# Unequal parts of the sequences in a GRU, and the new state's shares by parts

**Profile.** How to read it: one execution, slowest core, us unless ns; L and a number is a source line. 1 busy time by engine, 2 the same in 40 slices (tenths; PEclk the granted TensorE clock), 3 DMA queues, 4 the chain that set the end, 5 groups by cost and what they waited for, 6 DMA issues and landing times.

```text
span 330.8 us, 10616 instructions; the slowest of 8 cores (328.0 to 330.8 us)
## 1 busy us (share of the span) xinstructions
PE 318.3 (96%) x3746; PEld 210.7 (64%) x3746; DVE 230.3 (70%) x1418; ACT 245.5 (74%) x1207; POOL 95.9 (29%) x110
## 2 busy tenths in 40 slices
PE   8899999999999999999999999999999999999994
PEld 5766666666666666666666666666666666666662
DVE  2566777677777777677767777777767776777764
ACT  4577777777777777777777777777777777777764
POOL 5423323233232232332323323223233232332200
PEclk9999999999999999999999999999999999999999
DMA  4100010000000000001000000000000000100000
GB/s 90 34 20 24 18 27 19 24 26 20 27 21 22 26 19 26 25 18 27 19 26 24 19 27 20 24 26 18 26 25 18 26 18 27 28 16 26 19 2 4
DMA packets 4197, 7.82 MB, mean 24 GB/s; under 512 B 2288, under 2 KB 2544, under 8 KB 4144
## 3 DMA queue, kind: packets, MB, share of 16 engines
q0 software_dynamic: 3200, 6.56, 7.3%
q1 hardware_dynamic: 800, 0.57, 0.9%
q10 hardware_dynamic: 144, 0.00, 0.0%
HBM read 7.10 MB, written 0.03 MB: 22 GB/s over the span
## 4 chain that ended last, share of the span: by engine, by line
PE 81%; DVE 10%; ACT 5%; issue 2%; DMA 1%; ACTq 0%; DVEq 0%
PE bank L310 50%; PE bank L297 27%; DVE bank L494 5%; ACT gated L429 4%; PE bank L312 3%; DVE bank L497 3%; DVE zh L503 2%; DMA items_sb<-items 1%; PE bank L305 0%; ACT L451 0%; ACT bank L419 0%; ACT z L432 0%; ACT bank L418 0%; ACT bank L420 0%; ACT bank L435 0%
## 5 line engine op out<-in xcount | busy, mean ns | idle before, releaser
L266 POOL DMA_INDIRECT x<-emb,row x100 | 94.5, 945 | 213.5 <-DVE bank L497 206.3
L494 DVE TENSOR_TENSOR_SCAN bank<-gated,bank 128x64 f32<-128x64 f32 x200 | 59.1, 296 | 93.9 <-ACT gated L429 93.5
L297 PE MATMUL bank<-xT,W_sb 128*128 128x256 f32 x288 | 100.7, 431 | 0.0
L429 ACT ACTIVATE gated<-bank 128x32 f32<-128x32 f32 x200 | 40.3, 201 | 65.6 <-PE bank L312 64.9
L310 PE MATMUL bank<-h,U_sb 128*64 128x64 f32 x796 | 88.6, 234 | 0.0
L312 PE MATMUL bank<-h,U_sb 128*64 128x64 f32 x796 | 88.6, 234 | 0.0
L310 PEld LDWEIGHTS bank<-zh,U_sb 128*64 128x64 f32 x398 | 38.0, 134 | 68.0 <-DVE zh L503 34.7
L507 DVE SCALAR_TENSOR_TENSOR nzc<-z,bank 128x32 f32<-128x32 f32 x398 | 72.9, 189 | 0.0
L435 ACT ACTIVATE bank<-bank 128x32 f32<-128x32 f32 x398 | 71.7, 183 | 0.2 <-DVE bank L494 0.2
L310 PE MATMUL bank<-zh,U_sb 128*64 128x64 f32 x398 | 65.4, 246 | 6.5 <-DVE zh L503 1.5
L312 PE MATMUL bank<-zh,U_sb 128*64 128x64 f32 x398 | 65.4, 246 | 0.0
(11 more groups left out here) (56 smaller groups left out, 249.8 us busy)
## 6 DMA issues: line engine op xcount, KB each, us to landing
x<-emb,row POOLq DMA_INDIRECT x100, 2.5
W_sb<-W SPq DMA_DIRECT2D x1, 192.0 KB, 3.8
U_sb<-U SPq DMA_DIRECT2D x1, 192.0 KB
items_sb<-items SPq DMA_DIRECT2D x1, 50.0 KB, 2.0
Wout_sb<-Wout SPq DMA_DIRECT2D x1, 50.0 KB
bout_sb<-bout SPq DMA_DIRECT2D x1, 50.0 KB
probs_out<-probs SPq DMA_DIRECT2D x1, 25.0 KB, 1.8
both<-b_both ACTq DMA_DIRECT2D x1, 3.0 KB, 2.1
```

The costliest lines, as they stand in the source:

```text
L266: pool.indirect_dma_start(x[:, q, :], None, emb, bass.IndirectOffsetOnAxis(row[:, q:q + 1], 0)).then_inc(s_x[q % GATHERS], 16)
L297: return pe.matmul(cols, gate(W_sb, n), xT[g % 2][:, :], start=False, stop=False, skip_group_check=True)
L429: act.activation(half(r, 0), half(step_cols(r_bank, t), 0), ACT.Sigmoid).then_inc(s_r_and_share, 1)
L494: dve.tensor_tensor_scan(scanned(t, 0), pairs(gated, 0), pairs(cand_step(t), 0), 0.0, ALU.mult, ALU.add).then_inc(s_pre, 1)
```

**Starting point.**

| | before |
|---|---|
| time, median of 3 | 332.33 us (332.26 to 333.55) |
| profiled execution | 332.62 us, span of its slowest core 330.8 us |
| spans of the cores | 328.0 to 330.8 us |
| granted TensorE clock | 0.996 to 1.000 |
| PE busy | 318.3 us (96%) |
| ACT busy | 245.5 us (74%) |
| DVE busy | 230.3 us (70%) |
| POOL busy | 95.9 us (29%) |

**Reference program.**

```
x = emb[items]                       # [512, 200, 128]
for t in range(200):
    gx = x[:, t] @ W + b_i;  gh = h @ U + b_r
    z  = sigmoid(gx_z + gh_z)
    r  = sigmoid(gx_r + gh_r)
    hh = tanh(gx_h + r * gh_h)
    h  = z * h + (1 - z) * hh        # kept where the item is 0
out = softmax(h @ Wout + bout)       # 100 classes
```

**Patch.** The first part becomes 40 sequences and the second 24, on all of ScalarE's and VectorE's work in parts. The reset share of nzc and the candidate share of h are issued in these two parts, each after its own part of nzc or h. The gathers are released by the second tanh of a step instead of its second scan, and gathers 4 to 7 wait for gathers 0 to 3.

```
--- before.py
+++ after.py
@@ -35,6 +35,7 @@
 WARM_GAP = 3
 PINNED = 1.0e30
 HALVES = 2
+FIRST = 40
 
 
 def gru(nc: bass.Bass, items, emb, W, U, b_both, Wout, bout, out):
@@ -90,7 +91,7 @@
         nzc = sb("nzc", [P, SEQS])
         z = sb("z", [P, SEQS])
         gated = sb("gated", [P, 2 * SEQS])
-        scanned_early = sb("scanned_early", [P, SEQS])
+        scanned_early = sb("scanned_early", [P, 2 * (SEQS - FIRST)])
         r = gated[:, 1::2]
         exps = sb("exps", [SEQS, CLASSES])
         probs = sb("probs", [SEQS, CLASSES])
@@ -102,9 +103,10 @@
 
         r_bank, z_bank, c_bank = bank[0:2], bank[2:4], bank[4:6]
 
-        scanned_first = bank[6][:, 0:SEQS]
-        HALF = SEQS // HALVES
-        assert SEQS == HALVES * HALF and HALVES == 2
+        scanned_first = bank[6][:, 0:2 * FIRST]
+        assert HALVES == 2 and 0 < FIRST < SEQS
+        part = [slice(0, FIRST), slice(FIRST, SEQS)]
+        part_pairs = [slice(0, 2 * FIRST), slice(2 * FIRST, 2 * SEQS)]
         warm = bank[7][:, COLS:2 * COLS]
         logits = bank[6][0:SEQS, 0:CLASSES]
         turned = bank[7][:, 0:COLS]
@@ -142,11 +144,11 @@
 
         def half(tensor, i):
 
-            return tensor[:, i * HALF:(i + 1) * HALF]
+            return tensor[:, part[i]]
 
         def pairs(tensor, i):
 
-            return tensor[:, i * 2 * HALF:(i + 1) * 2 * HALF]
+            return tensor[:, part_pairs[i]]
 
         def scanned(t, i):
 
@@ -257,10 +259,12 @@
             for q in range(TILES):
                 if q >= GATHERS:
                     pool.wait_ge(s_x[q % GATHERS], q // GATHERS * 16)
+                elif q >= SINGLES:
+                    pool.wait_ge(s_x[q - SINGLES], 16)
                 if q == AT_ONCE:
                     pool.wait_ge(s_turned, 1)
                 elif q >= SINGLES:
-                    pool.wait_ge(s_pre, HALVES * (gather_after(q) + 1))
+                    pool.wait_ge(s_tanh, HALVES * gather_after(q) + 2)
                 if q == FIRST_ROWS:
                     pool.wait_ge(s_row, 2 * ROW_STEPS)
                 pool.indirect_dma_start(x[:, q, :], None, emb, bass.IndirectOffsetOnAxis(row[:, q:q + 1], 0)
@@ -319,10 +323,14 @@
 
             def new_share(t):
 
+                pe.wait_ge(s_shares, SHARES * t - 1)
+                by_columns(half(step_cols(r_bank, t), 0), minus_U[:, :], half(nzc, 0), False, True)
                 pe.wait_ge(s_shares, SHARES * t)
-                by_columns(step_cols(r_bank, t), minus_U[:, :], nzc[:, :], False, True).then_inc(s_reset, 1)
+                by_columns(half(step_cols(r_bank, t), 1), minus_U[:, :], half(nzc, 1), False, True).then_inc(s_reset, 1)
+                pe.wait_ge(s_h, HALVES * t - 1)
+                by_columns(half(cand_h_step(t), 0), gate(U_sb, 2), half(h, 0), False, True)
                 pe.wait_ge(s_h, HALVES * t)
-                by_columns(cand_h_step(t), gate(U_sb, 2), h[:, :], False, True).then_inc(s_r_and_share, 1)
+                by_columns(half(cand_h_step(t), 1), gate(U_sb, 2), half(h, 1), False, True).then_inc(s_r_and_share, 1)
                 by_columns(step_cols(z_bank, t), gate(U_sb, 0), h[:, :], False, True).then_inc(s_update, 1)
 
             def write_banks(banks, pieces):
```

**Forecast.** The prediction took the kernel as bound by its recurrence, 200 serial steps of 1.58 us. Terms 0.006 - 0.015 - 0.035 gave about -0.04 us a step, counted as 0.035, 7 us in 200: 325.5 us, range 321.5 to 331.5.

**Outcome.** New time over old: 1.0124, so slower.

The changed kernel takes 336.91 us (336.01 to 337.40, 4 runs) against 332.32 us: a ratio of 1.0124, 95% interval 1.0100 to 1.0148. It is slower. The cores don't agree on it.

The account below looks back on a forecast made before the run.

Parts of the forecast that it names:

- The chain sigmoid, scans, tanh, nzc, reset matmuls sets the step: The recurrence: 200 serial steps of 1.58 us, each bound by this chain; the change shortens it by about 0.04 us.
- The unequal parts bring about 0.01 us: ScalarE and VectorE: first sigmoid 0.006 us longer, last tanh and last nzc together about 0.015 shorter, scans even.
- The main term: TensorE's reset share: 24 columns instead of 64 wait for the last nzc, so the last pass ends some 0.035 us earlier.
- The update sigmoid has little slack: Side path after the second half of h: its sigmoid ends just as the first tanh starts; gain counted as 0.035 us.
- the way to a slower time, 338 us: If short matmuls cost as much as full ones, sums come 0.05 us later, update sigmoid sets the tanh; slower: chance 0.12.
- The later release of the gathers is off the path: GpSimd's gathers: their later release and new waits cost nothing, as the rows are fetched steps ahead.
- The step that failed: TensorE: eight added short matmuls with weight loads a step, given no cost in the sum, only in the slower case.

**Why the prediction was right about the step and wrong about the time.**

The main cause of the measured outcome: the matmul instructions that the split adds (3746 become 5338 in the trace) make the signals of TensorE (the rises of its semaphores) on four of the eight cores come late in the steps with a gather. With such matmuls alone, on zeros, added to the kernel before, it took 414.2 us instead of 332.9, its held-up cores 406 to 415 us and its free ones 330. With the unequal parts alone and no added matmuls it took 330.5 us. In the changed kernel itself core 5 loses 0.12 us in each of about 93 steps with a gather, some 11 us, against a gain of 0.04 us in each of 200 steps. What is late is the rise of TensorE's semaphore: 0.36 us after the start of the last reset matmul in a step with a gather, 0.24 in one without.

- *The chain sigmoid, scans, tanh, nzc, reset matmuls sets the step, and the change shortens it by about 0.04 us.* Right. On cores 0 to 3 the step went from 1.58 to 1.54 us and the span from 328.0 to 329.4 down to 321.3 to 321.9 us. Had all cores done so, the time would be near the forecast of 325.5.
- *The unequal parts bring about 0.01 us.* Right: alone they gave 330.5 us instead of 332.9, and a step 0.005 us shorter on the free cores and 0.010 on the others. (The 0.006 us that it counts for 8 more columns of the first sigmoid is 0.0075 by its own two durations, 0.20 us for 32 columns and 0.23 for 64; the sum stays at 0.04.)
- *The main term is that only 24 columns instead of 64 follow the last nzc, so that the last pass ends 0.035 us earlier at 1 ns a column.* The size came out, 0.032 us, by some luck: the working is another. With the parts alone and with the whole change the last nzc ends at the same 1.134 us after the first sigmoid, and the next sigmoid comes at 1.571 and 1.539 us. From the start of the last pass to that sigmoid only 0.005 us is gained (0.268 to 0.263 us). The other 0.026 us come from its start: the two passes of 64 columns that follow the wait for nzc start 0.106 us apart, the two of 24 columns, which follow those of the first part, 0.058 us. Splitting in equal parts gave a step of 1.555 us.
- *The update sigmoid has little slack, and on the way to a slower time, 338 us, it comes 0.05 us late and sets the tanh.* It does come late, on all cores: with the parts alone it starts 0.33 us after the first sigmoid, with the whole change 0.38, and it ends at 0.61, where the first tanh starts (0.60). But this costs next to nothing: the first nzc starts at 0.82 us in both kernels. For the 338 us the prediction gives no sum.
- *The later release of the gathers is off the path.* True by itself: alone in the kernel before it made no difference (ratio 0.9987, 0.9969 to 1.0006). But the gathers are on the path through what they do to TensorE's signals. With the split in, the place of the gather decides between 337 us (second tanh), 365 (second part of h), 390 (first tanh) and 413 (second scan, where it was before). So this part of the change took off most of the damage that the split does.
- *The step that failed* is the price of the extra matmuls. The prediction put it at nothing in its sum, and even in its way to a slower time counted only their own time on TensorE, in each step and on all cores. The time, 336.9 us, came out close to the 338 us of that way, but by luck: cores 0 to 3 have those late update sums and still gain their 7 us. What was missing is a hold-up on half of the cores, in every second step: 0.12 us in a step with a gather on the slowest core. In the kernel before a step takes 1.58 us with a gather and without, so none of its rows shows the term.
- The prediction also read one core's step as that of all eight. Before, they differed by 2.8 us; after, by 12.9.

What stays open is the way on which the signals are held up. Shown are its conditions: a step with a gather, enough matmul instructions with their weight loads around it, and, for all but a small part, one half of the chip, which was cores 4 to 7 on one chip and 0 to 3 on the other. No kernel leaves the gathers out, and nothing tells GpSimd's work on a gather from the transfer that it starts. That the matmuls start on time while their semaphores rise late puts the hold-up between the two; that a queue there drains slowly during a gather is argued, not shown.

The recording itself is a rival cause that isn't ruled out, and the traces speak for a link. They hold fewer semaphore rises on one half of the chip, in every kernel the half that is held up on that chip: in the changed kernel 4582 to 4694 records on each of cores 4 to 7 against 5336 to 5347 on each of the others. In the kernel before, where no core is held up, it is 4741 to 4879 on cores 0 to 3 against 5349 to 5352, and the missing ones go with the gathers: of some 140 rises by ScalarE and VectorE that fall 1.0 to 1.2 us after the start of a gather, core 3 has none in its trace and core 6 has all. So on that half a gather disturbs the records even where it costs no time. All executions here were recorded ones, each with its cores' spans and clocks, so it isn't known whether the kernel is held up without the recording. The Trainium skill (NOTIFIC — the notification-queue block, section 7.1) says that the block that takes in the engines' records holds back its producers rather than lose a record inside. Whether that happened here no run can tell.

**What to carry to other kernels.**

A split of matmuls that wins a few hundredths of a microsecond on a chain of waits also adds instructions, and these can have a price that their own duration doesn't show. Where TensorE's stream is dense and GpSimd issues gathers, look at all cores, as one core's rows don't stand for eight, and compare the steps with a gather with those without; a gain on the undisturbed cores is lost if the slowest is the metric. A cheap test is to add the same number of idle matmuls to the kernel as it is, before the dependences are rebuilt.

**What the runs showed of the hardware.**

- In steps with a gather (0.94 us on GpSimd) what waits for TensorE on other engines came late by up to 1 us, on four cores of eight, with no change of the clock (0.98 to 1.00) and with the matmuls starting on time; their semaphores rose late (0.36 us after the last reset matmul's start instead of 0.24 in the changed kernel), and the waiting engine started 0.02 us after the rise with a gather and without. With the gathers released by the second scan, it started 0.47 us after the gather's end, both in the split kernel (153.66 against 153.19) and in that with extra matmuls (104.83 against 104.36). That is no general distance: it was 0.57 us in the changed kernel, and with half of the extra matmuls the engine started 0.29 us ahead of the gather's end.
- With the gathers released by the second scan it sets in steeply with the number of matmul instructions: at 3746 in 330 us nothing, at 4542 a hold-up of 0.23 us, at 5338 one of about 1 us.
- The half of the chip that is held up could be told in a kernel that isn't: its traces lacked some 10% of the semaphore rises (about 4810 against 5350 in the kernel before), most of them 0.6 to 1.4 us after the start of a gather.
- A pair of matmuls of 24 columns with its two weight loads can take as long in the stream as one of 64: in the averaged steps the two passes of the last reset part start 0.058 us apart, and so do those of the update sum in the kernel before. Behind a wait those of 64 columns started 0.106 us apart. So the split gained by having matmuls run already when the last part came, 0.026 us at the start of the last pass, and 0.005 us behind it.
